# Reordering the opening and the even bodies of a fused mixture-of-experts and Mamba kernel

**Profile.** How to read it: one execution, slowest core, us unless ns; L and a number is a source line. 1 busy time by engine, 2 the same in 40 slices (tenths; PEclk the granted TensorE clock), 3 DMA queues, 4 the chain that set the end, 5 groups by cost and what they waited for, 6 DMA issues and landing times.

```text
span 5822.1 us, 66909 instructions
## 1 busy us (share of the span) xinstructions
PE 4627.1 (79%) x13259; PEld 1367.2 (23%) x13259; DVE 5275.9 (91%) x4497; ACT 4528.6 (78%) x6861; POOL 5157.2 (89%) x2128
## 2 busy tenths in 40 slices
PE   8877887778877788777887788777887778877887
PEld 3222222222222222222222222222222222222222
DVE  2499999999999999899999999999999999999998
ACT  3588778787878877787877877878777878788786
POOL 0299999999999989999999999999999999899998
PEclk8887888878887888887887888887888888888888
DMA  4377767767767677677677677677776776776776
GB/s 109 83 169 172 171 164 170 174 160 176 176 163 174 161 173 173 159 172 170 163 170 170 164 172 169 163 173 164 170 175 164 168 176 160 173 173 161 170 174 153
DMA packets 419916, 959.63 MB, mean 165 GB/s; under 512 B 56944, under 2 KB 57193, under 8 KB 384984
## 3 DMA queue, kind: packets, MB, share of 16 engines
q1 hardware_dynamic: 419544, 955.73, 69.1%
HBM read 771.41 MB, written 184.11 MB: 164 GB/s over the span
## 4 chain that ended last, share of the span: by engine, by line
DVE 23%; issue 21%; PE 19%; DMA 14%; ACT 12%; POOL 5%; SPq 3%; DVEq 1%; ACTq 1%; POOLq 0%
DVE X L1386 15%; DMA bc_d<-bc 6%; DVE X L1370 5%; PE ps L783 4%; ACT ps L1105 3%; POOL X L1492 3%; PE ps L762 3%; DMA xp<-in_x 3%; PE ps L708 3%; PE ps L817 2%; DVE hid L1350 2%; PE ps L788 2%; DMA lo_d<-bc 2%; SPq L541 1%; DMA lo<-lo_d 1%
## 5 line engine op out<-in xcount | busy, mean ns | idle before, releaser
L1492 POOL TENSOR_TENSOR X<-X,cR 128x2048 f32<-128x2048 f32 x768 | 3478.2, 4529 | 61.8 <-POOL carry L1490 0.2
L1386 DVE TENSOR_TENSOR_SCAN X<-ps,carry,X 128x512 f32<-128x512 f32 x2688 | 3264.8, 1262 | 156.0 <-ACT ps L1105 134.1
L1105 ACT ACTIVATE ps<-hi,amat 128x512 f32<-128x512 f32 x2048 | 1374.6, 682 | 659.0 <-DVE X L1386 655.8
L1482 POOL TENSOR_TENSOR X<-lo,bR 128x2048 f32<-128x2048 f32 x258 | 1168.0, 4527 | 36.5 <-DMA lo<-lo_d 35.5
L1370 DVE TENSOR_TENSOR X<-hi,ps 128x2048 f32<-128x2048 f32 x512 | 1159.1, 2264 | 11.2 <-PE ps L817 9.9
L817 PE MATMUL ps<-X,red 128*32 128x512 f32 x6144 | 896.2, 663 | 330.4 <-POOL X L1492 328.8
L783 PE MATMUL ps<-win,w_u 97*128 97x512 f32 (+1 forms) x2080 | 1106.3, 681 | 1.8 <-ACT xr L1060 0.9
L1105 ACT ACTIVATE ps<-lo,amat 128x512 f32<-128x512 f32 x1026 | 687.0, 677 | 132.4 <-DVE X L1386 90.7
L798 PE MATMUL ps<-xr,wd 128*96 128x512 f32 (+1 forms) x520 | 458.0, 979 | 321.9 <-ACT xr L1060 272.6
L708 PE MATMUL ps<-xp,w 96*128 96x512 f32 x768 | 493.6, 775 | 103.4 <-DMA xp<-in_x 102.0
L783 PEld LDWEIGHTS ps<-win,w_u 97*128 97x128 f32 (+1 forms) x2080 | 372.0, 189 | 658.6 <-issue 644.7
(11 more groups left out here) (125 smaller groups left out, 4124.9 us busy)
## 6 DMA issues: line engine op xcount, KB each, us to landing
hi<-hi_d SPq DMA_DIRECT2D x516, 512.0 KB, 8.4
bR<-bc_d SPq DMA_DIRECT2D x516, 256.0 KB, 4.5
cR<-bc_d SPq DMA_DIRECT2D x516, 256.0 KB, 7.2
lo<-lo_d SPq DMA_DIRECT2D x516, 256.0 KB, 4.7
hi_d<-S SPq DMA_DIRECT2D x258, 256.0 KB, 8.1
y_d<-yf SPq DMA_DIRECT2D x128, 256.0 KB, 9.6
yb<-y_d SPq DMA_DIRECT2D x112, 256.0 KB, 9.0
win<-xn_d SPq DMA_DIRECT2D x130, 196.3 KB
```

The costliest lines, as they stand in the source:

```text
L1105: A_(p_a[i % RING][:, :], dt, ACT.Exp, scale=amat[:, column(i):column(i) + 1]).then_inc(s_exp, 1)
L1386: V.tensor_tensor_scan(h, a, h, 0.0 if head else carry[:, i:i + 1], ALU.mult, ALU.add).then_inc(s_scan, 1)
L1482: G.tensor_tensor(batch(par, s), lo[:, LOW:2 * LOW, :].unsqueeze(1).to_broadcast([P, 2, 2, CH]), quads(bR, par, s), ALU.mult).then_inc(s_b ...
L1492: G.tensor_tensor(batch(par, s), batch(par, s), quads(cR, par, s), ALU.mult).then_inc(s_hc, 1)
```

**Timings so far.**

| | before |
|---|---|
| time, median of 3 | 5826.39 us |
| profiled execution, its own time | 5823.86 us |
| its span in the profile | 5822.1 us |
| PE busy | 4627.1 us (79%) |
| DVE busy | 5275.9 us (91%) |
| ACT busy | 4528.6 us (78%) |
| POOL busy | 5157.2 us (89%) |
| mean granted TensorE clock | 0.821 of full speed |
| DVE scans L1386, x2688, idle before them | 156.0 us, ended mostly by ACT's exp L1105 (134.1) |
| PE hidden layer L708, x768, idle before it | 103.4 us, ended mostly by DMA xp<-in_x (102.0) |
| POOL times B L1482, x258, idle before it | 36.5 us, ended mostly by DMA lo<-lo_d (35.5) |

**Reference program.**

```python
# layer 0: mixture of 4 experts per pixel, the best 2 by the router
logits = tokens @ router_w.T + router_b
gates = softmax over the top 2 logits, zero for the other experts
for ei in range(4):
    hid = gelu(tokens @ fc1_w[ei].T + fc1_b[ei])          # 96 -> 192
    out = out + gates[..., ei:ei+1] * (hid @ fc2_w[ei].T + fc2_b[ei])
x = x + scale[0] * out
# layer 1: layer norm over the channels, then Mamba forward and backward over the 4096 pixels
x_norm = (x - mean) * rsqrt(var + 1e-5) * gamma + beta
xr, z = split(x_norm @ W_in)                              # 192 channels each
xr = silu(causal conv of 4 taps (xr) + conv_b)
dt = softplus((xr @ W_x)[:6] @ W_dt + b_dt);  B, C = the other 2 x 16 columns
h = exp(dt * A) * h + (dt * xr) * B                       # scan, 192 channels x 16 states
y = (sum over the states of h * C + xr * D) * silu(z)
out = 0.5 * (forward + backward) @ W_out + x
```

**Change tried.** In the opening, the store of piece 5 (x2p) is issued ahead of the first chunk's stores and replication instead of behind them; the copy of the gates comes ahead of the first two GELU tiles, and their transpose ahead of the first two hidden tiles; y's bank is opened within piece 7; the first two exponentials come ahead of the last waits of ScalarE, and both of GpSimd's first products with B come ahead of its last `normalise`. In the bodies, the load of x (196 KB) stands ahead of the store of B and C in even bodies; in even backward bodies the sum of batch 1 comes behind one hidden tile instead of three; and in odd bodies the third gated tile comes at scan 17 instead of 16.

```diff
+GATED = ((14, 15, 16), (14, 15, 17))
@@ piece_fills
-    return h + gt + ln + (y if j < NCH - 1 else []), g
+    return gt + h + ln + (y if j < NCH - 1 else []), g
@@ SyncE, opening
             for j in range(NCH - 1):
                 store_x2(0, j, j, PROLOGUE.by[f"p{j}"])
-
-                for i in ROUTED[j + 2] if j + 2 < NCH else ():
-                    if i > 3:
-                        load_router_x(i)
-                store_xn(0, j, j)
-                if j == 4:
+                if j == 5:
                     store_bc(0, 0)
                     load_b(0, 0)
                     load_c(0)
                     store_low(0, 0)
                     load_low(0, 0)
                     store_high(0, 0)
                     load_high(0, 0)
+
+                for i in ROUTED[j + 2] if j + 2 < NCH else ():
+                    if i > 3:
+                        load_router_x(i)
+                store_xn(0, j, j)
@@ SyncE, body
                 if fin:
                     load_residual(*finished(img, q, rev, odd))
+                if not odd:
+                    wait_alone(s_xs, pc - NCH + 1)
+                    load_piece(nimg, j)
                 store_bc(n + 1, nxt)
...
                 load_b(n + 1, nxt)
                 store_low(n + 1, nxt)
-                if not odd:
-                    wait_alone(s_xs, pc - NCH + 1)
-                    load_piece(nimg, j)
                 wait_alone(s_exp, n * NT + LOW * BATCH)
@@ TensorE, opening
                 u = by[f"p{j}"]
+                if j > 0:
+                    gates_transposed(0, j, u)
                 hidden_first(j, 0, u)
                 hidden_first(j, 1, u)
                 if j > 0:
-                    gates_transposed(0, j, u)
                     ln_mean(by[f"p{j - 1}"])
+                if j == NCH - 1:
+                    open p_y: its wait and 4 matmuls, from behind the loop
@@ TensorE, body, even
-                    for m in range(3):
-                        hidden(m, pc, u)
+                    hidden(0, pc, u)
+                    if not rev:
+                        hidden(1, pc, u)
+                        hidden(2, pc, u)
                 sum_states(n, 1, par)
+                if rev and not odd:
+                    hidden(1, pc, u)
+                    hidden(2, pc, u)
@@ ScalarE, opening
                     copy_x2(by[f"p{j - 1}"], j - 1)
+                    copy_gates(u)
                 gelu_tiles(u, range(2))
                 if j > 0:
-                    copy_gates(u)
                     ln_centred(by[f"p{j - 1}"], j - 1)
...
+            for i in range(LEAD):
+                exp_dA(0, i, 0)
             (the waits for the last two gated tiles and for p_y's opening)
-            for i in range(LEAD):
-                exp_dA(0, i, 0)
@@ VectorE, body
-                    if i in (14, 15, 16):
-                        gate_hidden((3 if odd else 0) + i - 14, u)
+                    if i in GATED[odd]:
+                        gate_hidden((3 if odd else 0) + GATED[odd].index(i), u)
@@ GpSimd, opening
                 normalise(j)
                 if j == 5:
-                    times_b(0, 0, 0)
-            times_b(0, 1, 0)
+                    for s in range(LOW):
+                        times_b(0, s, 0)
```

More of the change, by code:

```diff
@@ L849, in _ @@
                 if j > 0:
-                    gates_transposed(0, j, u)
                     ln_mean(by[f"p{j - 1}"])
+                if j == NCH - 1:
+                    bank, at = by[f"p{NCH - 2}"].at["Y2"]
+                    pe.wait_ge(s_pf[bank], at + 2)
+                    for k in range(CH // P):
+                        last = mm(p_y[:, P * k:P * k + P], ident[:, :], ident[:, :], start=(k == 0), stop=(k == CH // P - 1), skip_group_check=True)
+                    last.then_inc(s_open, 1)
                 hidden_first(j, 2, u)
@@ L888, in _ @@
                     expert_bias(u)
[L889 to L893, removed]
             for m in (HT - 2, HT - 1):
```

**Outcome.** The kernel now needs 1.1% less time.

The changed kernel takes 5760.58 us (median of 4 runs, 5758.44 to 5763.48), the kernel before 5825.32 us beside it; the ratio is 0.9891 with a 95% interval of 0.9878 to 0.9903.

A forecast was written before the change was run, and what follows sets the result against it. It took the opening and 64 even bodies, with VectorE (91% busy) and GpSimd (89%) nearly full, as what matters: 5826 - 19 (opening) - 27 (backward bodies) - 2 (forward bodies, later gate) = 5778 us, range 5745 to 5810.

The forecast's parts named there:

- Steady part: Backward bodies: VectorE's 7.1 us wait before gating y per eight bodies, 57 us over eight images, half refilled; 27 us saved.
- Forward bodies and the later gate: Forward bodies, and the later gate in odd bodies: worth little, 2 us saved.
- Opening: Before the first scan body: earlier store, gates' copy and y's bank, less a late high replication; 19 us saved in all.
- The store: Opening: piece 5's x2p store, issued ahead of the replication, lets ScalarE copy piece 6 sooner; about 12 us.
- the gates' copy: Opening: layer norm's mean no longer waits for a late copy of the gates; 1.2 us in each of seven pieces, 8 us.
- the earlier opening of y's bank: Opening: opening y's bank earlier takes 1.8 us off the chain of waits.
- a late high replication: Opening: the first high replication comes late and loses some of the gain, leaving 19 us in all.
- The way to the other side: 64 even bodies: x ahead of the B and C store delays low replication 1 us each, +64 us, 5871 us; slower 0.05.

**Why the prediction was right.**

**The main cause.** Of the 60.4 us between the two traces 24.4 come ahead of the first scan and 36.0 in the bodies, and those because the load of x in even bodies is issued early. With the load of x alone put back the changed kernel went from a ratio of 0.9891 to 0.9979 of the time before, 51 us of the 64. In the trace TensorE's wait for x falls from 102.0 to 1.5 us, and VectorE's wait ahead of gating y falls from 93.3 to 28.9 us. In the median of the backward even bodies of images 1 to 7 x is issued 1.95 us after the body's first scan instead of 14.30, and the first hidden tile starts at 16.92 instead of 19.03.

**Steady part, 27 us forecast for backward bodies.** The step took 7.1 us of waits ahead of gating y in eight backward bodies, 57 in all, and counted on half of it being filled by other waits. That held: the 64 backward bodies together took 31.6 us less. Over all bodies two waits lost 80.6 us and 41.8 came back elsewhere, 14.8 as waits for ScalarE's exponentials and 27.0 ahead of the product with B. The latter is mostly in odd bodies and goes with the later gate: with x alone moved, that wait is 11.2 us in all, against 9.9 before and 36.9 in the changed kernel. What the forecast did not part is the two edits behind the gain. Putting only the sum back to its old place gave 0.9894 against 0.9891, and the kernel before with only x early showed next to no wait for gating y in backward even bodies (0.01 us). The sum was late because the hidden tiles ahead of it stood waiting for x, not because there were three of them. Where x is late and the sum is early, most of the wait just moves to the scans that wait for ScalarE and to the product with B.

**Forward bodies and the later gate, 2 us forecast.** The 64 forward bodies together took 4.3 us less, near the forecast, but by luck: it is 14.6 us less in images 1 to 7 and 10.3 more in image 0, and the forecast had neither. In forward even bodies VectorE's gaps fell from 2.77 to 2.32 us, also by x (2.22 with x alone moved); in odd forward bodies they stayed (2.32 and 2.35 us). Why image 0 lost is traced only for body 0 (2.0 us). In odd forward bodies the later gate cut the wait ahead of the third gated tile from 0.76 to 0.12 us and gave 0.57 back ahead of the product with B. It was never run by itself, so what it is worth in time is open.

**Opening, 19 us forecast.** It measured 24.4 us at the first scan and 20.5 at the start of image 1. The store was forecast at 12 us; with it put back behind the replication the first scan came 18.2 us later. This is the term that was sized too small. It missed that the copy of piece 6 itself could come earlier than in the old trace: TensorE ends that piece at 224.5 us and not at 231.3 (231.5 in the forecast), and at 229.6 with the gates' copy put back, so 5 of these 7 us come from the gates' copy in the pieces before. That copy was forecast at 8 us; with it put back the first scan came 8.4 us later. The two overlap, so their sum may exceed 24.4. For the earlier opening of y's bank the forecast took 1.8 us. ScalarE's wait of 5.37 us for it, ahead of the first exponentials, is gone, but the edit was not run by itself: from the copy of piece 6 to the first scan it took 20.8 us before, 16.0 now and 19.4 with the gates' copy put back, which leaves 1.4 us for the bank and the other reorderings together. The loss that the forecast took off for a late high replication did not come: it is issued at 230.54 us, against 231.12 before.

The 11 us that the store of piece 5 took to land behind the replication did not vanish. In the changed kernel the next store behind the replication of the high rows is that of the normalised piece, at 232.45; the chain of waits gives it 11.04 us to land, where before the x2p store behind the same 2 MB took 11.08. It now falls on GpSimd's last `normalise` and, through that, on the loads at the head of body 0 (x issued at 247.79 us), where VectorE waits 2.21 us ahead of a gated tile. The Trainium skill (DMA: Bandwidth & Descriptors, Queues, rings and completion order) says that on each DMA engine a row's descriptors are consumed in ring order; a small store behind 2 MB on the same queue, 11 us in both traces, agrees.

The table load between the copy and the mean takes 1283 ns in the profile. The Trainium skill (ScalarE: Activation LUTs, What ACT_TABLE_LOAD costs) states about 1283 ns for the load and some 1380 ns of drain beside it. The first figure agrees; no row here shows the second, since GELU starts 1.29 us behind the start of the load (207.72 and 209.01 us).

**What the forecast did not see.** The opening and x work on each other. With the opening's edits alone the first scan came 22.4 us earlier, but body 0 gave back 9.3 of it, since VectorE stood 10.18 us ahead of a gated tile whose x was issued only at 262.68 us; that kernel took 5814.6 us, a ratio of 0.9973. With x early too, body 0 gave back 2.0 us.

**The way to the other side.** The forecast's rival had the low replication 1 us later in each even body, +64 us. It is later, but by about half of that: in backward even bodies it is issued 19.04 instead of 18.48 us after the first scan, in forward ones 17.74 instead of 17.40. GpSimd's wait for it doubles from 35.5 to 71.2 us, and not by x alone: 14.2 us of the 35.7 added lie ahead of the first scan and in body 0, and there they come with the opening's edits alone too (17.5 us before the second body, 18.2 in the changed kernel, 4.0 before); 16.6 lie in the even bodies of images 1 to 7, and there x is the cause (7.7 us before, 24.3 in the changed kernel, 11.0 with x put back). This price was paid by an engine that had room for it: GpSimd's idle time ahead of its copies of the scans' last column fell from 287.7 to 228.6 us at the same time.

**What stays open.** Opening alone (16 us) and x alone (27 us) make 43 of 64. Body 0 explains some 7 of the difference (9.3 us given back against 2.0). The rest lies within the two intervals (7 us and 10 us to either side) and two chips, and was not settled. TensorE's granted clock is a rival to look at: it was 0.829 in the mean of the changed kernel's four executions and 0.822 in twenty of the kernel before. Among those twenty, 0.001 of clock goes with 2.5 us of time (a straight line through them, an estimate), so up to 16 of the 64 us might go with the clock, without it being known which causes which. It does not explain x's share: the ten executions with x put back had 0.826 in the mean, 6 us by the same estimate, and took 51 us longer.

**What to carry to other kernels.**

In a program-ordered DMA queue, put a load that has no data to wait for ahead of stores that have: behind a store and the reload that waits for it, it inherits their delay, here 12 us in each even body, of which 2 us reached the first matmul that reads it. A wait names the last releaser and not the cause: the wait for the sum was a wait for x one step earlier, and with x late the earlier sum only moved most of it to other instructions. After a saving in the opening, look at what the first steady round then waits for, since that can take it back.

**What the runs showed of the hardware.**

- The kernel before took 5827.1 us on one chip and 5804.9 on another (medians of 20 and 7 runs), 0.4% apart, 22 us, more than the whole opening saved when run alone (16 us); the parts of one change are best run on one chip.
- In the opening the granted clock of TensorE differed between executions of the same stretch: from 61 to 97 us it was 0.76 in the kernel before and 0.62 in the changed one. There 16 matmuls of the router took 3.64 us (from 61.38) in the changed kernel and the same ones 1.92 (from 62.55) before, and the copy of piece 1 came 3.3 us later (91.91 and 88.64 us). Two kernels with the same opening up to there copied it at 88.2 us. TensorE was busy for 34.49 and 32.93 of these 36 us, and why the level differed was not found.
- The landing of one and the same 196 KB load of x depends on when it is issued: 9.3 us in the median of the backward even bodies (9.5 in the forward ones) where it is issued 1.8 us into the body, against 5.2 us (5.1) where it is issued some 14 us into it. With x alone moved the medians are 9.2 and 6.2 us, with x alone put back 5.0 and 4.7. Which transfers it meets at the earlier place was not traced.
